# Linear attention: masked sums of k v over token tiles, added up on VectorE instead of TensorE

## The diff under test

`sums` makes one matmul for each of the first three token tiles, each with its own start and stop, instead of six that accumulate (1, 2 and 3 of them). VectorE masks all three blocks as before, in one operation of 387 columns, and then adds block 0 to block 1, and block 1 to block 2, within `sm`: two operations of 128x129 from SBUF to SBUF, each of which waits for the one before by a new semaphore `own_ready`. `sm_ready` is raised by the last of them.

```diff
@@ sums (TensorE)
                 for i in range(TPS - 1):
-                    for j in range(i + 1):
-                        m = pe.matmul(QB[:, i * OV:(i + 1) * OV], kf[u][:, j * P:(j + 1) * P], vx[u][:, j, 0:OV],
-                                      start=(j == 0), stop=(j == i))
+                    m = pe.matmul(QB[:, i * OV:(i + 1) * OV], kf[u][:, i * P:(i + 1) * P], vx[u][:, i, 0:OV],
+                                  start=True, stop=True)
                 m.then_inc(s_done, 1)
@@ sequence (VectorE)
                 dve.wait_ge(s_done, s + 1)
                 TT(sm[u][:, :, :], QB[:, 0:(TPS - 1) * OV].rearrange("p (t c) -> p t c", c=OV),
-                   headmask.unsqueeze(1).broadcast_to([P, TPS - 1, OV]), ALU.mult).then_inc(sm_ready, 1)
+                   headmask.unsqueeze(1).broadcast_to([P, TPS - 1, OV]), ALU.mult).then_inc(own_ready, 1)
+                for i in range(1, TPS - 1):
+                    dve.wait_ge(own_ready, s * (TPS - 2) + i)
+                    TT(sm[u][:, i, :], sm[u][:, i, :], sm[u][:, i - 1, :], ALU.add
+                       ).then_inc(own_ready if i < TPS - 2 else sm_ready, 1)
                 if before:
                     normalise(s - 1)
```

More of the change, by code:

```diff
@@ L209, in build @@
         v_ready, qf_ready, kf_ready, kv_ready = sems("v_ready qf_ready kf_ready kv_ready")
+        (own_ready,) = sems("own_ready")
         s_done, sm_ready, kc_done, kcs_ready, pk_ready = sems("s_done sm_ready kc_done kcs_ready pk_ready")
```

## The program it belongs to

```python
q = (elu(q) + 1) * scale
k = elu(k) + 1
# over chunks of tokens, S and Z start at zero
attn = einsum('bhld,bhmd->bhlm', q, k) * causal
num = einsum('bhlm,bhme->bhle', attn, v) + einsum('bhld,bhde->bhle', q, S)
den = attn.sum(-1) + einsum('bhld,bhd->bhl', q, Z)
S = S + einsum('bhmd,bhme->bhde', k, v)
Z = Z + k.sum(axis=2)
out = num / den          # then @ W_out.T
```

## The kernel as it stood

| | |
|---|---|
| time, median of 3 runs (lowest to highest) | 815.73 us (815.49 to 816.27) |
| the profiled execution's own time | 815.07 us |
| its span in the profile | 813.2 us |
| mean granted TensorE clock | 0.972 |
| TensorE matmuls busy | 672.5 us (83%), 5286 instructions |
| VectorE busy | 670.4 us (82%), 1826 instructions |
| ScalarE busy | 525.5 us (65%) |
| GpSimd busy | 518.1 us (64%) |

### Its profile

The page is one execution under the profiler, slowest core; times in us unless marked ns, Lnnn a source line. Parts: engine busy times, 40 slices in busy tenths (PEclk is TensorE's granted clock), DMA queues, the critical chain, the costliest instruction groups (busy, mean ns, idle before and its releaser), DMA issues.

```text
span 813.2 us, 18826 instructions
## 1 busy us (share of the span) xinstructions
PE 672.5 (83%) x5286; PEld 596.0 (73%) x5286; DVE 670.4 (82%) x1826; ACT 525.5 (65%) x1451; POOL 518.1 (64%) x516
## 2 busy tenths in 40 slices
PE   0425555498799999943999999979999999999996
PEld 0314434287698898842989999968888898898995
DVE  5789999676499999951999888847998888888888
ACT  2758777233588989941899999956744455444554
POOL 0177777777777777773577720067777777777750
PEclk9999999999799999985999999989999999999999
DMA  8712344661567777633677765532232233223211
GB/s 274 310 68 98 133 178 178 220 208 47 163 213 228 220 226 221 218 102 100 197 222 218 231 200 174 159 98 66 79 92 80 79 83 91 79 80 90 67 57 39
DMA packets 99232, 119.63 MB, mean 147 GB/s; under 512 B 16704, under 2 KB 84416, under 8 KB 99008
## 3 DMA queue, kind: packets, MB, share of 16 engines
q1 hardware_dynamic: 82752, 84.90, 32.9%
q0 software_dynamic: 16384, 33.59, 13.5%
HBM read 58.39 MB, written 60.03 MB: 146 GB/s over the span
## 4 chain that ended last, share of the span: by engine, by line
PE 51%; POOL 31%; issue 12%; DVE 3%; ACT 1%; DMA 1%; DVEq 0%; SPq 0%; POOLq 0%
POOL expert_rows L400 31%; PE bank L719 13%; PE ob L826 6%; PE kvb L816 5%; PE bank L819 5%; PE ob L735 4%; PE kvb L693 3%; PE bank L809 3%; PE bank L709 2%; PE bank L703 2%; PE bank L744 2%; PE bank L688 1%; PE ob L762 1%; PE ob L764 1%; PE ob L730 1%
## 5 line engine op out<-in xcount | busy, mean ns | idle before, releaser
L400 POOL DMA_INDIRECT expert_rows<-xr,sidx x256 | 257.2, 1005 | 118.0 <-issue 80.6
L418 POOL DMA_INDIRECT W<-expert_out,gidx x128 | 130.9, 1023 | 94.4 <-ACT wslot L554 55.7
L418 POOL DMA_INDIRECT xr<-expert_out,gidx x128 | 129.7, 1013 | 55.9 <-issue 38.7
L1167 DVE TENSOR_SCALAR tiles_b<-kvb,wslot 128x256 f32<-128x256 f32 x192 | 92.7, 483 | 59.5 <-PE kvb L816 59.2
L826 PEld LDWEIGHTS ob<-wslot,tiles_c 128*128 128x128 f32 x768 | 111.0, 192 | 17.0 <-DVE tiles_c L1178 3.6
L826 PE MATMUL ob<-wslot,tiles_c 128*128 128x128 f32 x768 | 118.0, 276 | 0.0
L816 PE MATMUL kvb<-tiles_a,wslot 128*128 128x256 f32 x384 | 116.6, 386 | 0.0
L819 PE MATMUL bank<-tiles_a,wslot 128*128 128x256 f32 x384 | 116.1, 384 | 0.0
L560 ACT ACTIVATE tiles_a<-bank 128x256 f32<-128x256 f32 x192 | 73.2, 382 | 55.2 <-PE bank L809 37.1
L809 PE MATMUL bank<-cst,xin 128*128 128x128 f32 x384 | 74.9, 278 | 31.6 <-DMA xin<-expert_rows 24.0
L554 ACT ACTIVATE wslot<-W 128x386 f32 x192 | 100.0, 521 | 0.3 <-issue 0.3
(11 more groups left out here) (160 smaller groups left out, 1350.9 us busy)
## 6 DMA issues: line engine op xcount, KB each, us to landing
xin<-expert_rows SPq DMA_DIRECT2D x192, 128.0 KB
expert_out<-yo SPq DMA_DIRECT2D x192, 128.0 KB
expert_rows<-zeros SPq DMA_DIRECT2D x66, 128.0 KB, 17.9
W<-weights SPq DMA_DIRECT2D x1, 6176.0 KB, 18.1
spill<-xc SPq DMA_DIRECT2D x16, 320.0 KB, 2.2
expert_rows<-xr,sidx POOLq DMA_INDIRECT x256
out<-xres SPq DMA_DIRECT2D x16, 256.0 KB
xc<-spill SPq DMA_DIRECT2D x14, 256.0 KB
```

The source lines that it names most:

```text
L400: pool.indirect_dma_start(out=xs[g][:, :], out_offset=bass.IndirectOffsetOnAxis(ap=sidx[:, n:n + 1], axis=0), in_=xr[:, s * L + t * E:s * ...
L418: pool.indirect_dma_start(out=yg[s % GATHERED][:, c * E:(c + 1) * E], out_offset=None, in_=yd[s // GSEQ][:, :], in_offset=bass.IndirectOff ...
L1167: TS(glu[u], GLB[u][:, 0:FT], wslot[q][:, WROW - 2:WROW - 1], LIMIT, ALU.add, ALU.min).then_inc(glu_ready, 1)
```

## Forecast, written ahead of the run

VectorE was taken to hold TensorE at the first `outer` and `attT`; 11.5 sequences x 0.54 us = 6.2 us, with a little won in sequence 2, gave 815.7 + 6.1 = 821.8 us, range 817.5 to 825.

## On the chip

The kernel needs nearly the same time, 0.44% more.

| | before | after |
|---|---|---|
| median | 815.76 us (10 runs) | 818.7 us (10 runs, 817.38 to 821.6) |
| the profiled execution's own time | 815.07 us | 820.32 us |
| its span | 813.2 us | 818.5 us |
| TensorE matmuls busy | 672.5 us | 664.0 us |
| VectorE busy | 670.4 us | 679.4 us |

The ratio of the times is 1.0044, with a 95% interval of 1.0026 to 1.0061, so the kernel is slower by 2.1 to 5.0 us. (The two medians alone give 1.0036; the ratio is estimated over the fast runs, without the one of the ten of before that took 938.58 us.) TensorE has 96 matmul instructions fewer and VectorE 32 operations more.

What follows compares the result with a forecast made beforehand.

Steps and rivals of the forecast that it cites:

- That the halved matmuls would become idle time: TensorE's `sums`: half the matmul instructions removed, 0.75 us a sequence, nearly all becoming idle time ahead of the prefix sums.
- The cost of the additions: VectorE, right ahead of `attT`: about 0.29 us for 129 columns, 0.64 us for both additions with their waits.
- The delay per sequence: `project_out` starts about 0.54 us later, some 0.1 us of its lead being spare; a loop carries this into each sequence.
- at both places: TensorE is held by VectorE at the first `outer`, needed by the prefix sums, and at `attT`, needed by `project_out`.
- Which sequences pay: Of sequences 2 to 15, about 11 or 12 pay the delay: 11.5 x 0.54 = 6.2 us.
- the win of sequence 2: Sequence 2, with no additions of expert rows, may win a little.
- the way to the other side: VectorE's idle time absorbs the additions, TensorE alone sets the pace: up to 10.5 us back, about 805.5 us; faster: chance 0.12.
- Sequences 0 and 1: The mask waits for the last matmul there, so the saving and the cost cancel.

## Review

### Why the prediction was right in its direction and too high in its size

**The main cause.** The two additions stand in VectorE's order ahead of the operation that makes `attT`, for which TensorE's output projection waits, and from there the delay runs in a loop into the next sequence. A steady sequence takes 19.28 us instead of 18.83. With the additions alone, and all six matmuls kept, it takes the same 19.28 us; with the complete change but the additions behind `attT` it takes 18.68 us, and the kernel takes 810.21 us, 0.994 times the time of before (0.9918 to 0.9962). The change as made takes 1.0044 times (1.0026 to 1.0061). That the delay runs on is seen from the projection's first weights to the next sequence's k features: 12.54 us in both kernels.

**That the halved matmuls would become idle time: mostly right.** The prediction said that TensorE would save 0.75 us a sequence and nearly all of it would turn into a wait for VectorE's first product. The matmuls took 1.50 us before and 0.83 us after, so 0.67 us were saved. TensorE's idle time before the prefix sums, which need that product, grew from 0.20 to 0.71 us, and so 0.51 us of the saving bought nothing. With the three matmuls alone and no additions, a steady sequence took the other 0.16 us less (18.83 to 18.67); with the additions present the saving was 0.00 us. A view of busy shares misleads here: TensorE was busy in all of 37.66 us of two sequences, and still most of its saved work bought nothing. The Trainium skill, "Perfetto Trace Analysis", section "Identifying the Most-Contended Engine", has the busiest engine optimized first, and adds that for TensorE matmul busy time is a poor measure of how near the limit it is. By the rule, fewer matmuls should have paid; in a steady sequence the traces show 0.16 us of 0.67 us at most, and agree with the reservation.

**The cost of the additions: nearly right.** The prediction took 0.29 us for an operation of 129 columns and 0.64 us for both with their waits. The second addition of a pair took 0.29 us, the first 0.34 us in the steady sequences, and `attT` starts 0.70 us later behind the mask. The Trainium skill, "VectorE: DVE Perf Modes", section "The TRN2 errata — SBUF-src ops pay a fixed extra latency per instruction", has (N + 151) / 0.96 ns for a float32 addition of two tensors. An estimate by it is (129 + 151) / 0.96 = 292 ns; the second additions agree with it, and the first ones took 0.05 us more, for which no run shows the reason. The mask took 554 ns for 387 columns, so an estimate from the two operations is 1.01 ns a column, (554 - 293) / (387 - 129), and 0.16 us of the 0.29 us do not depend on the columns.

**The delay per sequence: right in kind, too large.** The prediction took 0.54 us, from 0.64 us of additions and 0.1 us that `project_out` had to spare. It was 0.45 us. Both terms were off: the additions put `attT` off by 0.70 us, and 0.24 us was to spare, since before the change TensorE was held there by its own work. `project_out` loaded its first weights 1.00 us after the start of `attT` before and 0.76 us after it now; 0.70 - 0.24 gives 0.46 us, and 0.45 us was measured. The prediction said that VectorE held TensorE at both places, the first product and `attT`. In the kernel before it did at neither: TensorE itself set the pace, with 0.16 us to spare at the first product and 0.24 us at `attT`. That 0.54 came near 0.45 us is in part luck, as the two errors, 0.06 and 0.14 us, have opposite effects.

**Which sequences pay: the step that failed.** The prediction took 11 or 12 paying sequences, said that VectorE is busy without a break from the k features to `attT`, and put down "a little", 0.1 us in its sum, as the win of sequence 2. Eleven paid: from the k features of sequence 4 to those of 15 the change takes 4.83 us more (212.09 against 207.26). But sequences 2 and 3 took 1.23 us less (36.13 against 37.36), and the same 36.13 with the matmuls alone. In the trace before, the mask was held up there by the last matmul of the sums, for 3.44 us in sequence 2 and for 0.73 us in sequence 3, which is all of the 4.2 us that this wait has in the 14 sequences; the prediction had the 4.2 us among its rows and did not use it. VectorE comes early there, probably because no or one addition of expert rows falls into these two sequences, against four in a steady one; that was not tried alone. The shorter sums pay 0.56 us in sequence 2 (18.53 to 17.97) and all their 0.67 us in sequence 3 (18.83 to 18.16). With 0.4 us at the end, the attention of sequences 2 to 15 takes 4.0 us more, where 6.1 us had been forecast; the timed ratio gives 3.6 us (2.1 to 5.0). (A slip of no weight: the way to the other side, 815.7 - 10.5 us, ends at 805.2 us and not at 805.5.)

**Sequences 0 and 1: no loss, as said, but not for the reason given.** The saving and the cost were to cancel out there. In the traces they do not: from the k features of sequence 0 to the last output projection of sequence 1 it is 36.54 us instead of 37.31, 0.77 us less. (The projection starts at 197.14 us instead of 198.87; the other 0.96 us lie ahead of those k features, where nothing was changed.) But the experts' first transposes (L809) start no earlier, and TensorE sits idle for 9.72 us ahead of them where it was 7.23 us. Before:

```profile
198.87 0.49 PE L762 MATMUL ob<-prm,attT 128*128 128x128 f32 x2 [0.82 <-DVE attT L1112]
...
208.16 1.16 PE L809 MATMUL bank<-cst,xin 128*128 128x128 f32 x4 [7.23 <-issue]
```

After:

```profile
197.14 0.49 PE L762 MATMUL ob<-prm,attT 128*128 128x128 f32 x2 [0.81 <-DVE attT L1112]
...
208.91 1.15 PE L809 MATMUL bank<-cst,xin 128*128 128x128 f32 x4 [9.72 <-issue]
```

From 150 to 330 us the chain of waits runs through GpSimd's scatter of the rows (`expert_rows`, 76% of it before and 77% after), not through attention. Why the transposes start at just that time was not tried.

**What is no part of the change.** The two profiled executions differ by 5.25 us. The k features of sequence 2 already start 1.27 us later in the one of after (541.17 against 539.90), at the end of the experts' tiles, which the change does not touch. In the three other kernels they start at 539.63, 539.50 and, with the matmuls alone, which has the least work of all, at 542.83 us. This start differs by 3.3 us over the five traces without following the edits; a difference of two traces is therefore best taken stage by stage.

### What to carry to other kernels

When two engines both run with small gaps, follow the loop from one iteration to the next, and ask of each operation added or removed whether it stands ahead of what the other engine waits for; here moving two additions behind one operation turned a loss of 0.44% into a gain of 0.6%. Work taken from an engine that is busy all the time is worth only the slack down to the next loop that limits, which was 0.16 us out of 0.67 us. First and last iterations often have other work beside them, and so another limit: sum them by themselves.

### What the runs showed of the hardware that was not expected

In these traces an operation of VectorE that depends on the one before does not overlap with its end, and one that does not depend on it does. Operations of 512 columns follow one another every 0.60 us though each takes 0.68 us (from 711.01 to 712.81 us in the trace before), and `attT` started 0.47 us after the mask, which takes 0.55 us. The addition that waits for the mask starts 0.03 us after its end (659.24 + 0.55 to 659.82), 0.58 us after its start. So 0.11 us of the 0.70 us by which `attT` was put off are this lost overlap, and 0.59 us lie between the starts of the first addition and of `attT` (659.82 to 660.41).
